# A graph network's output add, issued between the two gather batches of a turn

### What does this kernel compute?

```python
h = jnp.maximum(_layernorm(x, axis=-1), 0.0)
x1 = h[src].reshape(-1, N_SEG, EXTENT)
x2 = edge_attr_512.reshape(-1, N_SEG, EXTENT)
i1, i2, i3 = (path_indices[:, 0], path_indices[:, 1], path_indices[:, 2])
contrib = path_coeffs[None, :, None] * x1[:, i1, :] * x2[:, i2, :]
edge_out = jnp.zeros((x2.shape[0], N_SEG, EXTENT)).at[:, i3, :].add(contrib)
out = jnp.zeros((n_nodes, OP_SIZE)).at[dst].add(edge_out.reshape(-1, OP_SIZE))
x = x + out
```

### Which lines change?

Each turn issues its add to the output before the second batch's index copy and gathers; before, it was issued behind them. All else is as it was, also the waits of the add itself.

```diff
             def gather_turn(item, n_place, start, turn, cuts, landed):
                 col = item * TI
                 for j in range(2):
+                    if j:
+                        add_rows(turn)
                     n = tiles_before(cuts[j])[-1]
                     pool.wait_ge(multiplied, group_before(turn, j * G))
                     pool.sem_inc(pool_steps, 1)
...
                     gather(j, range(0, n // 2), landed[j][0])
                     gather(j, range(n // 2, n), landed[j][1])
-                add_rows(turn)
                 pool.reg_mov(row_before, start + n_place * P)
                 pool.reg_alu(row_before, row_before, TOP, ALU.min)
```

### What does the profiler show before the change?

How to read it: one execution, slowest core, us unless ns; L and a number is a source line. 1 busy time by engine, 2 the same in 40 slices (tenths; PEclk the granted TensorE clock), 3 DMA queues, 4 the chain that set the end, 5 groups by cost and what they waited for, 6 DMA issues and landing times.

```text
span 1064.7 us, 22798 instructions
## 1 busy us (share of the span) xinstructions
PE 823.9 (77%) x5046; PEld 393.7 (37%) x5053; DVE 897.3 (84%) x2196; ACT 444.2 (42%) x1685; POOL 495.6 (47%) x572
## 2 busy tenths in 40 slices
PE   1788887997077896868788686888878688797878
PEld 0344443443032442523344242444425243443526
DVE  4667768844079999999999999999999999999991
ACT  3788887523501522426143242615324251522422
POOL 4222220444644636665454665646566664646500
PEclk9789998998578888898998889899888989998887
DMA  8000000054465656776565777656577765757610
GB/s 167 1 0 0 0 0 1 1 188 144 141 255 187 236 159 249 257 259 254 183 215 188 274 256 249 255 199 233 179 257 256 264 252 195 256 167 248 222 21 10
DMA packets 59517, 183.03 MB, mean 172 GB/s; under 512 B 20116, under 2 KB 20244, under 8 KB 54972
## 3 DMA queue, kind: packets, MB, share of 16 engines
q0 software_dynamic: 27616, 87.97, 26.2%
q1 hardware_dynamic: 22568, 88.88, 22.5%
q10 hardware_dynamic: 9268, 5.55, 1.9%
HBM read 173.71 MB, written 8.66 MB: 171 GB/s over the span
## 4 chain that ended last, share of the span: by engine, by line
PE 24%; DVEq 24%; DVE 23%; issue 18%; POOL 5%; ACT 4%; SPq 1%; DMA 1%; ACTq 0%; POOLq 0%; another core or an unknown queue 0%
DVE q_mem L858 18%; PE psum L1226 12%; DVEq L850 11%; DVEq L853 6%; PE psum L1211 5%; DVEq L858 4%; PE psum L1129 3%; PE psum L1140 2%; DVE x_mem L748 2%; PE psum L1126 1%; POOL x_mem L622 1%; POOL spare L515 1%; ACT S L1059 1%; ACT hot_mem L953 1%; POOL spare L518 1%
## 5 line engine op out<-in xcount | busy, mean ns | idle before, releaser
L858 DVE TENSOR_TENSOR q_mem<-x_mem 128x448 f32 (+2 forms) x1392 | 725.5, 599 | 54.5 <-DMA x_mem<-h_rows,src_now 31.1
L1226 PE MATMUL psum<-q_mem,hot_mem 128*32 128x512 f32 x2584 | 415.8, 717 | 144.3 <-DVE q_mem L858 78.3
L622 POOL DMA_INDIRECT x_mem<-h_rows,src_now x323 | 395.8, 1225 | 175.8 <-issue 93.0
L1059 ACT ACTIVATE S<-psum,coef 128x32 f32<-128x32 f32 (+1 forms) x800 | 148.1, 335 | 298.9 <-PE psum L1226 150.4
L1226 PEld LDWEIGHTS psum<-q_mem,hot_mem 128*32 128x32 f32 x2584 | 104.4, 127 | 414.7 <-issue 283.3
L1211 PEld LDWEIGHTS psum<-S,place 128*128 128x128 f32 x1600 | 188.3, 196 | 40.3 <-issue 40.2
L1211 PE MATMUL psum<-S,place 128*128 128x32 f32 x1600 | 194.8, 280 | 5.5 <-issue 5.4
L748 DVE TENSOR_SCALAR x_mem<-x_mem,spare 128x320 bf16<-128x320 f16 x323 | 77.6, 299 | 42.6 <-issue 38.2
L1140 PE MATMUL psum<-x_mem,hot_mem 128*128 128x320 bf16 x323 | 69.8, 338 | 27.2 <-DVE x_mem L748 16.6
L1071 ACT ACTIVATE acc<-psum 128x512 f32<-128x512 f32 x12 | 7.2, 598 | 198.9 <-PE psum L1211 198.9
L953 ACT ACTIVATE hot_mem<-x_mem,spare 128x128 bf16<-128x128 f16 x240 | 74.9, 389 | 21.9 <-PE psum L1140 21.4
(11 more groups left out here) (187 smaller groups left out, 443.4 us busy)
## 6 DMA issues: line engine op xcount, KB each, us to landing
x_mem<-in_edge_attr SPq DMA_DIRECT2D x60, 768.0 KB
x_mem<-in_edge_attr SPq DMA_DIRECT2D x35, 1024.0 KB
x_mem<-h_rows,src_now POOLq DMA_INDIRECT x323
out<-acc POOLq DMA_DIRECT2D x12, 256.0 KB, 4.2
x_mem<-in_x SPq DMA_DIRECT2D x1, 2304.0 KB
out<-x_mem ACTq DMA_DIRECT2D x9, 256.0 KB
h_rows<-x_mem ACTq DMA_DIRECT2D x9, 256.0 KB, 2.0
x_mem<-in_L_gnn_W SPq DMA_DIRECT2D x1, 1024.0 KB, 13.7
```

The costliest lines, as they stand in the source:

```text
L622: pool.indirect_dma_start(x1[:, j * TB + t, :], None, h2_dram[:, :], bass.IndirectOffsetOnAxis(ap=now, axis=0)).then_inc(landed, 16)
L858: return nc.vector.tensor_tensor(q[s % 2][:, 0:tiles, p % PG:p % PG + 1, :], x1_segs[:, first:first + tiles, ds(a, 1), :], x2_segs[:, firs ...
L1059: last = nc.scalar.activation(S[:, p * U:(p + 1) * U], sums, ACT.Copy, scale=coef[:, p:p + 1])
L1226: last = nc.tensor.matmul(ps[s % G][side * M:(side + 1) * M, :], hot[:, j * TB + k, :], q[s % 2][:, k, :, :].rearrange("p n u -> p (n u)") ...
```

### How fast was the old version?

| what | value |
|---|---|
| time, median of 3 runs | 1073.58 us (1066.22 to 1080.91) |
| the profiled execution's own time | 1066.36 us |
| its span in the profile | 1064.7 us |
| VectorE busy | 897.3 us (84%) |
| TensorE busy (matmuls) | 823.9 us (77%) |
| GpSimd busy | 495.6 us (47%) |
| ScalarE busy | 444.2 us (42%) |
| gathers (L622), GpSimd | 323, 395.8 us, mean 1225 ns |
| adds to the output (L617), GpSimd | 12, 11.9 us, mean 995 ns |
| DMA, mean over the span | 172 GB/s |

### Faster or slower?

The kernel now needs 29.8% more time.

The changed kernel takes 1387.86 us (median; 1381.14 to 1403.81) against 1071.15 us for the kernel before, measured beside it (1061.08 to 1080.91, and one run of 4156.66): a ratio of 1.298, 95% interval 1.293 to 1.304. The ratio is that of the runs in the chip's faster state alone, so it differs a little from that of the two medians. The kernel is slower, as forecast, but by some 85 us more than the forecast 1303 us, and outside the range of 1277 to 1335.

What follows compares the result with a forecast made beforehand. VectorE was taken as the bound, its gathers hidden before the change. With 12 pauses of 19.4 us making 233 us, and 4 us coming back, 1073.6 + 233 - 4 is about 1303 us, between 1277 and 1335.

Steps and rivals of the forecast that it cites:

- The cause: GpSimd, each turn: batch 1's gathers move from 614 us to behind 644 us, losing a head start of 31 us.
- The pause's size: VectorE between batches 0 and 1: rows there at 665.0 against 645.6, so 19.4 us a turn, 233 us over 12 turns.
- The step that failed: Next turn's batch 0: gathered under batch 1's slots and stays hidden; no cost was put on it.
- the prediction's 229: Whole kernel: the forecast's added time, 233 us for 12 turns' pauses less 4 us that come back.
- What came back: TensorE during VectorE's stalls: it catches up, which gives back a few us, taken as 4.
- The rival: Mixing runs ahead once VectorE pauses, acc ready a gather's length before batch 0's end: near 1073 us; given little (within 2%: 0.02).

### Why the prediction had the cause right and the size wrong

- **The cause.** The prediction said that the add holds up batch 1's gathers until acc is ready, in the second half of batch 0, so that VectorE has to wait out nearly a whole gather in every turn. That is the main cause: with the add in the changed place but nothing to wait for, the kernel took 1046.83 us, 0.994 of the kernel before (0.990 to 0.998), and with the add in its old place and the gathers alone waiting for acc it took 1297.29 us, 1.231 of it. VectorE's 12 pauses between its batches make 250.7 us in the changed kernel, where the kernel before has 2.6 and the one with the wait taken away 0.1.
- **The pause's size: mis-sized a little.** The prediction put it at 19.4 us a turn; it is 20.9. It had 2.2 us from the add's issue to the first gather (0.99 for the add, 1.2 for the index copy and its wait). It is 3.95 us (683.71 to 687.66), because the index copy took 2.44 us in the shown turn, and 2.2 to 3.0 over the turns. From the first gather to VectorE's restart are 20.1 us, where the prediction had 19.7 from the gathers at the layer's start, and acc was there some 0.5 us earlier against batch 0's end. Over 12 turns the pauses make 251 us instead of 233.
- **The step that failed: batch 1 was taken to run as before once its rows are there.** The prediction said that the next turn's gathers into batch 0 stay hidden under batch 1's slots. Their rows are in time, but in the changed kernel they cost VectorE 82 us: batch 1's slots take 432.4 us over the turns in place of 350.4, because VectorE's sequencer, whose register instructions take 0.04 to 0.30 us elsewhere, moves on in steps of about 0.7 us until these gathers are over. With these gathers held back until VectorE is through with batch 1's first slot, 9 us behind its restart, the stretch is gone (350.3 us), and the kernel takes 1333.54 us although batch 0's rows then come 3.5 us late. With the add in its old place and batch 1's gathers waiting for acc, the next gathers start 0.63 to 2.18 us ahead of the restart, behind the add, and the stretch is gone too (350.2 us); that kernel's 1297.29 us are 239.8 us above the kernel before, near the prediction's 229. The trace of before had a sign of it: in the first turn, where gathers were under way as VectorE began, batch 0 took 39.7 us against 31.2 in most later turns, with 11 register instructions of about 0.7 us. The prediction read the rows at the head of that turn, and not on to these:

```profile
299.27 0.62 DVE L858 TENSOR_TENSOR q_mem<-x_mem 128x448 f32 x1 [0.83 <-issue]
300.75 0.62 DVE L858 TENSOR_TENSOR q_mem<-x_mem 128x448 f32 x1 [0.86 <-issue]
302.18 0.63 DVE L858 TENSOR_TENSOR q_mem<-x_mem 128x448 f32 x1 [0.80 <-issue]
...
310.17 3.41 DVE L858 TENSOR_TENSOR q_mem<-x_mem 128x448 f32 x6 [2.33 <-issue]
```

- **What came back.** The prediction had about 4 us, as TensorE catches up during the pauses. Batch 0 got 11.4 us back, 8.5 of it the first turn's slow stretch, in which batch 1's gathers no longer run. The end of the kernel got 6.4 us: behind VectorE's last product lie 107 of TensorE's matmuls in place of 136, and the last 64 of the mixing took 8.4 us at a mean granted clock of 0.86 in place of 11.4 us at 0.62. That the pauses did it isn't shown: the kernel with the wait taken away has no pause and 16.4 us at its end all the same.
- **The sum.** 248.1 for the pauses, 82.0 for the slow stretch, less 11.4 and 6.4, and 1.6 elsewhere, make 313.9 us, the difference of the two spans. The prediction's 229 lacked the second of these terms.
- **The rival** that the prediction named, TensorE's mixing running ahead, did not happen: acc is copied about 4 us ahead of batch 0's end, as before (682.3 against 686.7; before 641.7 against 645.6).

What makes VectorE's sequencer slow is open. It goes with the gathers, since it ends about 2 us behind the last of them, and it doesn't come of VectorE's restart alone. The kernels show it in 11 turns, all with gathers that had begun 2.20 to 3.0 us ahead of VectorE, and in no turn where they had begun at most 2.18 us ahead, or behind it. But in the changed kernel one turn whose gathers began 2.8 us ahead of the restart has no slow stretch (29.4 us), and the one at 2.20 has a short one (32.7), and no run varied the lead step by step.

One candidate is the supply of instructions, as each of VectorE's turns has code of its own that runs once. The trace speaks against a late fetch: the instruction queue's packets come once for every 101 to 134 of VectorE's recorded instructions from 413 to 1276 us, slow stretch or not, and none lies between 705 and 727 us, where the shown stretch is. It doesn't tell when a packet was asked for, so the candidate isn't ruled out. The Trainium skill, page "Runtime: NRT & Kernel Launch", section "Instruction fetch mechanics", says that a sequencer fetches its instructions through a DMA queue of its own; these packets agree, as far as they keep step with VectorE's instructions.

### What carries over to other kernels?

An engine that issues in order hands each of its waits to all that stands behind it: before an instruction with a late wait is moved up, look at what then stands behind it, and when the next engine needs that. If such a place is wanted, give it older data: the add of the copy saved one turn earlier, in the same place, cost no pause at all. And a transfer whose wait is hidden need not be free: look for what it does to the instructions that run beside it, first where the trace of before already has the two meet.

### What did the runs show of the hardware?

- A gather of a 128-row tile takes GpSimd 0.95 us to issue while VectorE is idle and mostly 1.20 to 1.31 us beside VectorE's products where these follow each other without a gap, with 0.30 us between two in either case. The Trainium skill, page "GPSIMD Engine Reference", section "1. Specifications", says that GpSimd's interfaces to SBUF are shared with VectorE, with contention where a VectorE instruction has two inputs in SBUF; VectorE's products have two, and these times agree, though no run took the second input away.
- In ten of the changed kernel's turns VectorE's sequencer moved on in steps of about 0.7 us for 9 to 14 us at a time, until about 2 us behind the last gather of a batch: 82 register instructions took over 0.6 us and 110 under 0.02 us, where in the three other kernels that were run all 2940 took 0.04 to 0.30 us. VectorE's products stayed at about 0.59 us. So a gap that the trace calls "issue" on a busy engine can be the sequencer's.
